# A mixture-of-experts kernel: 12 of 32 columns of pair rows summed by identity matmuls on TensorE, low rows scaled on VectorE ahead of the last results, 42 dummy matmuls before the maximum

## The chip, the cores and the metric

The kernel runs on one core of a Trainium2 chip. The metric is the device time of one execution in microseconds (us), the median of several runs. The profile is of one execution, with times counted from the start of its span.

## What is computed

The reference takes 4096 token rows `x` of 256 numbers and returns `x` plus a small quantised layer applied to a mixture of 8 experts. Cut to what matters:

```python
xn = rms_w * (x * rsqrt(mean(x * x) + EPS))
gate_w = softmax(xn @ wg_W + wg_b + (cond @ gg_W + gg_b))
cw = the two largest gate_w of each token, 0 for the other experts
h1 = relu(x @ W1[e] + b1[e]); h2 = relu(h1 @ W2[e] + b2[e]); out_e = h2 @ W3[e] + b3[e]
moe = sum over e of out_e * cw[e]
i_scale = max(abs(moe)) / 127                     # over all tokens
q = clip(round(moe / i_scale), -128, 127)
x + (q @ sign_weights.T) * w_scale * i_scale + bias
```

The maximum over all tokens stands between the two layers: nothing of the second can be rounded before the last row of the first is there.

## The kernel before

**Experts.** Each token has two experts, the one with the lower and the one with the higher number. The tokens are sorted by expert into tiles of 256 (here 35 of them). In `turn`, which `turns` repeats on every engine, a tile's rows are gathered by GpSimd, transposed on TensorE, run through three layers (each float32 operand split into a rounded fp32r part and a rest), and the results get their bias on VectorE (L961, `y_both`) and are scattered by GpSimd (L528) to `pair_rows` in HBM: a token's row from its lower expert in the first 4096 rows, that from its higher one behind. The turns overlap: the results of tile n - 1 (`results`) come in the turn of tile n. A last turn (`last=True`) has only the results of the last tile. In it TensorE fills the wait for the last hidden layer with ten dummies, `keep_busy(10)`; a dummy is a float32 matmul of `ident` with itself, 128 columns, whose result nobody reads (L1051).

**Pair rows.** All 4096 tokens lie in SBUF as 32 columns of 128 tokens, 256 numbers wide. SyncE loads the low rows in four quarters of 8 columns (`y_low`, L415) once all tiles of lower experts are scattered, and the high rows in four quarters (`y_high`, L421) as the tiles of the last expert land; the fourth quarter waits for the last scatter. A token's output is `w0 * low + w1 * high`, with the weights in `pair_w`. ScalarE scales all 32 low columns (L673). VectorE takes the high columns of three quarters, `scalar_tensor_tensor` per column (L1005), which multiplies by `w1` and adds the scaled low column. The fourth quarter is scaled by ScalarE (L679) and added by GpSimd in one instruction (L561). VectorE reduces each quarter to its largest magnitude per partition (L1010), then the four to one (L1011).

**Maximum.** TensorE waits for `high_scaled`, runs `keep_busy(22)`, transposes the 128 maxima (L1241), VectorE reduces them to one (L1013), TensorE spreads it to all partitions (L1243), and VectorE computes the scales (L1015 to L1018).

**Second layer.** Eight groups of four columns. Each is rounded in `y_high`, by ScalarE for groups 1, 4 and 6 (`BY_ACT`, L685) and by VectorE for the others (L1025), of which three run ahead of the first result and one behind each of the next groups' results (`AHEAD = 3`). TensorE transposes the 16 bit halves (L1256), ScalarE copies them out of PSUM (L694), TensorE multiplies (L1270), VectorE adds scale and `x` in two halves of 512 columns (L1035), and SyncE stores 512 KB per group (L426), all with waits on `ffn_done`, `qT_ready` and `res_ready`. Each engine works its instructions strictly in program order, with a wait holding back all behind it; the order is written by hand.

```python
for n in range(4):
    wait_scatters(2 + n if n < 3 else 1)
    sp.dma_start(quarter(y_high, n), token_rows(pair_rows, T, n)).then_inc(high_in[n], 16)
```

## Time and profile before

| | us |
|---|---|
| median of 3 runs | 527.16 (526.34 to 527.33) |
| the profiled execution's own time | 527.65 |
| its span | 525.8 |
| TensorE busy | 489.7 (93% of the span) |
| VectorE busy | 304.6 (58%) |
| ScalarE busy | 307.8 (59%) |
| GpSimd busy | 225.3 (43%) |

A span is what the profiler saw of an execution; the time of a run includes a little around it (1.85 us here). A busy share says nothing of which engine is waited for at the end of the kernel; the timelines and the chain of waits do. A line such as `L1005 SCALAR_TENSOR_TENSOR stage<-stage,pair_w,room` names the code line, the operation and the memory written and read; `y_high` lies in `stage`, `y_low` and `x_res` in `room`, and PSUM is `bank`. A float32 matmul is two records in the trace.

### The profile page before, as it was taken

The page shows a single profiled execution, that of the slowest core. Times are in us where ns is not written, and L with a number is a line of the kernel's source. Part 1 is how long each engine was busy: PE and PEld are TensorE (multiplying, and loading weights), DVE is VectorE, ACT ScalarE, POOL GpSimd, SP SyncE. Part 2 cuts the span into 40 slices and gives each one's busy share as a digit, 9 for nine tenths or more (in the row PEclk, how much of TensorE's full clock was granted, in tenths as well). Part 3 has the DMA queues.
Part 4 walks back from the last instruction along what each step waited for, and adds up shares of the span by engine and source line. Part 5 has one row for each costly group of instructions (what it writes and reads, how often), then busy time and mean ns, then how long its engine had stood idle before and what let it go on. Part 6 is the DMA issues. An engine that isn't in the chain of part 4 may idle for free.

```text
span 525.8 us, 12238 instructions
## 1 busy us (share of the span) xinstructions
PE 489.7 (93%) x4043; PEld 469.1 (89%) x4044; DVE 304.6 (58%) x479; ACT 307.8 (59%) x578; POOL 225.3 (43%) x351
## 2 busy tenths in 40 slices
PE   8997999899999999999999999999999999994374
PEld 5357999899999999999999999999999999993363
DVE  2487854584447735844477435844774763435876
ACT  4844544674548547754576447754875754449353
POOL 5003331674446544643456444644554553433300
PEclk9997999999999999999999999999999999998589
DMA  7862269415111511151114211151111147553218
GB/s 274 320 242 68 73 225 353 166 50 209 40 40 50 203 46 40 50 209 40 40 40 172 83 45 40 50 209 40 40 40 49 51 127 241 163 131 103 80 41 280
DMA packets 28741, 62.62 MB, mean 119 GB/s; under 512 B 3120, under 2 KB 20016, under 8 KB 27184
## 3 DMA queue, kind: packets, MB, share of 16 engines
q1 hardware_dynamic: 21248, 42.03, 22.5%
q0 software_dynamic: 6912, 18.88, 11.4%
q10 hardware_dynamic: 560, 1.44, 0.8%
q8 instruction: 11, 0.18, 0.1%
q14 instruction: 10, 0.08, 0.0%
HBM read 44.78 MB, written 13.37 MB: 111 GB/s over the span
## 4 chain that ended last, share of the span: by engine, by line
PE 81%; DMA 6%; DVE 5%; ACT 3%; issue 2%; SPq 1%; POOL 1%; DVEq 0%; ACTq 0%; POOLq 0%
PE bank L1176 18%; PE bank L1180 17%; PE bank L1177 17%; PE bank L1205 6%; PE bank L1206 6%; PE bank L1207 6%; PE bank L1051 4%; PE bank L1190 3%; DMA room<-in_x 2%; PE bank L1068 2%; SPq L397 1%; DMA rows<-in_x,take_now 1%; DMA stage<-pair_rows 1%; DMA pair_rows<-y_both,put_now 1%; DVE room L1035 1%
## 5 line engine op out<-in xcount | busy, mean ns | idle before, releaser
L636 ACT ACTIVATE bank<-bank,packed_sb 128x256 f32<-128x256 f32 x280 | 113.6, 445 | 168.1 <-PE bank L1180 155.5
L1176 PE MATMUL bank<-h1T_rounded,ring 128*128 128x256 f32 x560 | 139.3, 282 | 1.1 <-DVE h1T_rest L934 1.1
L1177 PE MATMUL bank<-h1T_rounded,ring 128*128 128x256 f32 x560 | 139.0, 281 | 0.0
L528 POOL DMA_INDIRECT pair_rows<-y_both,put_now x70 | 89.0, 1272 | 54.2 <-DVE y_both L961 26.9
L1176 PEld LDWEIGHTS bank<-h1T_rounded,ring 128*128 128x128 f32 x560 | 105.5, 188 | 1.7 <-issue 1.5
L1177 PEld LDWEIGHTS bank<-h1T_rounded,ring 128*128 128x128 f32 x560 | 105.3, 188 | 0.0
L934 DVE TENSOR_TENSOR h2T_rest<-bank,h2T_rounded 128x512 fp32r<-128x512 f32 x70 | 47.6, 688 | 99.4 <-ACT h2T_rounded L639 98.6
L1180 PE MATMUL bank<-h1T_rest,ring 128*128 128x256 f32 x560 | 89.3, 281 | 0.0
L512 POOL DMA_INDIRECT rows<-in_x,take_now x72 | 71.3, 990 | 41.2 <-POOL take_now L508 30.2
L1205 PE MATMUL bank<-ring,h2T_rounded 128*128 128x256 f32 (+1 forms) x280 | 81.9, 292 | 0.0
L934 DVE TENSOR_TENSOR h1T_rest<-bank,h1T_rounded 128x512 fp32r<-128x512 f32 x70 | 48.3, 691 | 57.3 <-ACT h1T_rounded L639 57.3
L1206 PE MATMUL bank<-ring,h2T_rounded 128*128 128x256 f32 (+1 forms) x280 | 78.9, 282 | 0.0
L1207 PE MATMUL bank<-ring,h2T_rest 128*128 128x256 f32 (+1 forms) x280 | 78.8, 282 | 0.0
L1180 PEld LDWEIGHTS bank<-h1T_rest,ring 128*128 128x128 f32 x560 | 76.2, 188 | 0.0
L1176 PE MATMUL bank<-xt_rounded,ring 128*128 128x256 f32 x280 | 73.7, 285 | 1.8 <-DVE ring L945 1.8
L1177 PE MATMUL bank<-xt_rounded,ring 128*128 128x256 f32 x280 | 73.4, 284 | 0.0
L945 DVE TENSOR_TENSOR ring<-stage,ring 128x1024 fp32r<-128x1024 f32 x56 | 66.1, 1242 | 7.3 <-ACT ring L654 6.8
L508 POOL COPY take_now<-take_row 128x1 int32 (+1 forms) x72 | 11.1, 185 | 117.9 <-PE bank L1190 112.7
L654 ACT ACTIVATE ring<-stage 128x1024 fp32r x56 | 54.6, 1047 | 5.1 <-issue 5.1
L1180 PE MATMUL bank<-xt_rest,ring 128*128 128x256 f32 x280 | 56.7, 284 | 0.0
L1176 PEld LDWEIGHTS bank<-xt_rounded,ring 128*128 128x128 f32 x280 | 53.3, 190 | 2.2 <-issue 2.2
L1177 PEld LDWEIGHTS bank<-xt_rounded,ring 128*128 128x128 f32 x280 | 53.4, 191 | 0.0
(199 smaller groups left out, 734.7 us busy)
## 6 DMA issues: line engine op xcount, KB each, us to landing
stage<-in_w SPq DMA_DIRECT2D x7, 2048.0 KB, 7.4
slot<-in_xT SPq DMA_DIRECT2D x8, 512.0 KB, 9.3
ring<-ring SPq DMA_DIRECT2D x4, 1024.0 KB, 5.0
room<-in_x SPq DMA_DIRECT2D x8, 512.0 KB, 8.3
room<-pair_rows SPq DMA_DIRECT2D x4, 1024.0 KB, 5.5
stage<-pair_rows SPq DMA_DIRECT2D x4, 1024.0 KB, 5.4
out<-room SPq DMA_DIRECT2D x8, 512.0 KB, 4.4
stage<-in_w SPq DMA_DIRECT2D x4, 512.0 KB, 12.1
```

The lines of the kernel that those rows point to most:

```text
L512: nc.gpsimd.indirect_dma_start(rows[h][:, :], None, x, bass.IndirectOffsetOnAxis(ap=take_now[h][:, 0:1].bitcast(U32), axis=0)).then_inc(ga ...
L528: nc.gpsimd.indirect_dma_start(pair_rows, bass.IndirectOffsetOnAxis(ap=put_now[h][:, 0:1].bitcast(U32), axis=0), y[h][:, :], None).then_in ...
L636: last = nc.scalar.activation(part, part, ACT.Relu, bias=bias[:, bass.ds(e * MK + (2 * b + m), 1)])
L654: nc.scalar.activation(ring[:, side_at(1 - n % 2, k)], stage[:, bass.ds(stage_at(done, k), CH)], ACT.Copy).then_inc(chunks_rounded, 1)
L934: V.tensor_tensor(dst[1][:, col], psum[b][:, :], dst[0][:, col].bitcast(F32), ALU.subtract).then_inc(ready, 1)
L945: V.tensor_tensor(ring[:, rest], stage[:, bass.ds(stage_at(done, k), CH)], ring[:, rounded].bitcast(F32), ALU.subtract).then_inc(chunks_do ...
L1176: PE.matmul(dst, rounded, part, start=(k == 0), stop=False)
L1177: PE.matmul(dst, rest, part, start=False, stop=False)
L1180: last = PE.matmul(dst, rounded, src[1][:, k * TW:(k + 1) * TW], start=False, stop=(k == chunks - 1))
L1205: PE.matmul(dst, part[0], rounded, start=(k == 0), stop=False)
L1206: PE.matmul(dst, part[0], rest, start=False, stop=False)
L1207: last = PE.matmul(dst, part[1], rounded, start=False, stop=(k == MK - 1))
```

## The change

- **TensorE** adds 12 of the 32 columns of pair rows, in six pairs (`SUMMED`: columns 0 to 7 and 20 to 23): for each pair it multiplies `ident` with the scaled low pair and then with the scaled high pair, both float32 of 512 columns, into one PSUM bank. ScalarE copies the sum back to `y_high` (`copy_sum`). The dummies after them are 42 instead of 22, and no longer wait for the last quarter.
- **VectorE** scales the low rows of quarters 1 and 3 (`scale_low`, 16 instructions), in the last turn and ahead of the last tile's bias add. It combines quarters 1 and 3 and half of quarter 2, and its order of reductions is new.
- **ScalarE** scales low quarters 0 and 2, and the 12 high columns that TensorE sums.
- **GpSimd** adds no pair rows; its two last bias adds to `x_res` move ahead of the last scatter.
- **Second layer.** VectorE rounds all five of its groups before the first result. The last group is stored in two halves, each as its half of the result is ready.

```diff
@@ -211,7 +211,7 @@
-        amax = sb("amax", [P, 4])
+        amax = sb("amax", [P, 5])
...
@@ -229,6 +229,7 @@
+        p_sum = bank[0:4]
...
@@ -289,6 +290,7 @@
+        sum_done = sem("sum_done")
...
@@ -353,6 +355,14 @@
+        def chunks_of(first, end):
+            return slice(first * H, end * H)
...
+        SUMMED = [0, 2, 4, 6, 2 * QC + QC // 2, 2 * QC + QC // 2 + 2]
...
+        def pair_of(ap, n):
+            return ap[:, SUMMED[n] * H:(SUMMED[n] + 2) * H]
...
@@ -421,11 +431,16 @@
-            for g in range(NG):
+            for g in range(NG - 1):
...
-            sp.wait_ge(stored, 16 * NG)
+            for h in range(2):
+                sp.wait_ge(res_ready, NG + h)
+                sp.dma_start(out_v[:, NG - 1, 2 * h:2 * h + 2, :],
+                             group_of(x_res, NG - 1)[:, h * 2 * H:(h + 1) * 2 * H].rearrange("p (c h) -> p c h", c=2)
+                             ).then_inc(stored, 16)
+            sp.wait_ge(stored, 16 * (NG + 1))
...
@@ -546,19 +561,13 @@
-                if later(tile, n, 1):
-                    scatter(tile, n - 1)
...
+                if later(tile, n, 1):
+                    scatter(tile, n - 1)
...
-            pool.wait_ge(low_scaled, 4)
-            pool.wait_ge(high_scaled, 1)
-            last = slice(3 * QC * H, C * H)
-            nc.gpsimd.tensor_tensor(y_high[:, last], y_high[:, last], y_low[:, last], ALU.add).then_inc(high_summed, 1)
...
@@ -666,18 +675,31 @@
+            def scale(rows_of_pairs, k, first, end, done):
+                for c in range(first, end):
+                    part = rows_of_pairs[:, chunks_of(c, c + 1)]
+                    last = nc.scalar.activation(part, part, ACT.Copy, scale=pair_w[:, k, c:c + 1])
+                last.then_inc(done, 1)
...
+            def copy_sum(n):
+                act.wait_ge(sum_done, n + 1)
+                nc.scalar.activation(pair_of(y_high, n), p_sum[n % 4][:, :], ACT.Copy).then_inc(high_summed, 1)
...
+            act.wait_ge(low_in[0], 16)
+            scale(y_low, 0, 0, QC, low_scaled)
+            act.wait_ge(high_in[0], 16)
...
-                act.wait_ge(low_in[n], 16)
-                for c in range(n * QC, (n + 1) * QC):
-                    part = y_low[:, c * H:(c + 1) * H]
-                    last = nc.scalar.activation(part, part, ACT.Copy, scale=pair_w[:, 0, c:c + 1])
-                last.then_inc(low_scaled, 1)
...
-            act.wait_ge(high_in[3], 16)
-            for c in range(3 * QC, C):
-                part = y_high[:, c * H:(c + 1) * H]
-                last = nc.scalar.activation(part, part, ACT.Copy, scale=pair_w[:, 1, c:c + 1])
-            last.then_inc(high_scaled, 1)
+                scale(y_high, 1, 2 * n, 2 * n + 2, high_scaled)
+            act.wait_ge(low_in[2], 16)
+            scale(y_low, 0, 2 * QC, 3 * QC, low_scaled)
+            copy_sum(0)
+            copy_sum(1)
+            act.wait_ge(high_in[2], 16)
+            for n in (4, 5):
+                scale(y_high, 1, SUMMED[n], SUMMED[n] + 2, high_scaled)
+                copy_sum(n - 2)
+            copy_sum(4)
+            copy_sum(5)
...
@@ -951,6 +973,14 @@
+            def scale_low():
+                for n in (1, 3):
+                    dve.wait_ge(low_in[n], 16)
+                    for c in range(n * QC, (n + 1) * QC):
+                        part = y_low[:, chunks_of(c, c + 1)]
+                        last = V.tensor_scalar(part, part, pair_w[:, 0, c:c + 1], None, ALU.mult)
+                step(last)
...
@@ -972,6 +1002,8 @@
+                if last:
+                    scale_low()
...
@@ -995,19 +1027,31 @@
-            for n in range(4):
-                part = slice(n * QC * H, (n + 1) * QC * H)
-                if n < 3:
-                    dve.wait_ge(high_in[n], 16)
-                    dve.wait_ge(low_scaled, n + 1)
-                    for c in range(n * QC, (n + 1) * QC):
-                        col = slice(c * H, (c + 1) * H)
-                        last = V.scalar_tensor_tensor(y_high[:, col], y_high[:, col], pair_w[:, 1, c:c + 1],
-                                                      y_low[:, col], ALU.mult, ALU.add)
-                    step(last)
-                else:
-                    dve.wait_ge(high_summed, 1)
-                step(V.tensor_reduce(amax[:, n:n + 1], y_high[:, part], AX.X, ALU.max, apply_absolute_value=True))
+            def combine(first, end):
+                for c in range(first, end):
+                    col = chunks_of(c, c + 1)
+                    last = V.scalar_tensor_tensor(y_high[:, col], y_high[:, col], pair_w[:, 1, c:c + 1],
+                                                  y_low[:, col], ALU.mult, ALU.add)
+                step(last)
...
+            def largest_of(n, first, end):
+                step(V.tensor_reduce(amax[:, n:n + 1], y_high[:, chunks_of(first, end)], AX.X, ALU.max,
+                                     apply_absolute_value=True))
...
+            dve.wait_ge(high_in[1], 16)
+            combine(QC, 2 * QC)
+            largest_of(1, QC, 2 * QC)
+            dve.wait_ge(high_in[2], 16)
+            dve.wait_ge(low_scaled, 2)
+            combine(2 * QC, 2 * QC + QC // 2)
+            largest_of(2, 2 * QC, 2 * QC + QC // 2)
+            dve.wait_ge(high_summed, 4)
+            largest_of(0, 0, QC)
+            dve.wait_ge(high_in[3], 16)
+            combine(3 * QC, C)
+            dve.wait_ge(high_summed, 6)
+            largest_of(3, 2 * QC + QC // 2, 3 * QC)
+            largest_of(4, 3 * QC, C)
...
@@ -1018,13 +1062,12 @@
-            AHEAD = 3
...
-            for g in mine[:AHEAD]:
+            for g in mine:
...
@@ -1033,9 +1076,8 @@
-                last.then_inc(res_ready, 1)
-                if g + AHEAD < len(mine):
-                    round_group(mine[g + AHEAD])
+                    if h or g == NG - 1:
+                        last.then_inc(res_ready, 1)
...
@@ -1235,8 +1277,15 @@
-            pe.wait_ge(high_scaled, 1)
-            keep_busy(22)
+            for n in range(len(SUMMED)):
+                pe.wait_ge(low_scaled, 1 + n // 4)
+                pe.wait_ge(high_scaled, n + 1)
+                if n >= 4:
+                    pe.wait_ge(high_summed, n - 3)
+                PE.matmul(p_sum[n % 4][:, :], ident[:, :], pair_of(y_low, n), start=True, stop=False)
+                PE.matmul(p_sum[n % 4][:, :], ident[:, :], pair_of(y_high, n), start=False, stop=True
+                          ).then_inc(sum_done, 1)
+            keep_busy(42)
...
```

How the order of instructions moves, at three places. TensorE, from its last result matmul of the last turn to the transpose of the maxima; before:

```order
L1207 MATMUL bank<-ring,h2T_rest 128x256
L1051 MATMUL bank<-ident 128x128 [waits high_scaled]
L1051 MATMUL bank<-ident 128x128 x21
L1241 MATMUL bank<-ident,amax 1x128 [waits amax_ready]
L1243 MATMUL bank<-amax_row,ones 128x1 [waits amax_one]
```

and of the change (the six sums alternate L1285 and L1286; `room` is the low pair, `stage` the high one):

```order
L1249 MATMUL bank<-ring,h2T_rest 128x256
L1285 MATMUL bank<-room,ident 128x512 [waits high_scaled,low_scaled]
L1286 MATMUL bank<-stage,ident 128x512
...
L1285 MATMUL bank<-room,ident 128x512 [waits high_summed,high_scaled,low_scaled]
L1286 MATMUL bank<-stage,ident 128x512
L1093 MATMUL bank<-ident 128x128 x42
L1290 MATMUL bank<-ident,amax 1x128 [waits amax_ready]
L1292 MATMUL bank<-amax_row,ones 128x1 [waits amax_one]
```

Twelve matmuls of 512 columns stand where TensorE waited for the last quarter, and the 42 dummies wait for nothing but the matmuls ahead of them.

VectorE, in the last turn and behind it, up to the small reduction; before:

```order
L961 TENSOR_TENSOR y_both<-bank,b_b 128x512
L1005 SCALAR_TENSOR_TENSOR stage<-stage,pair_w,room 128x256 [waits low_scaled,high_in0]
L1005 SCALAR_TENSOR_TENSOR stage<-stage,pair_w,room 128x256 x7
L1010 TENSOR_REDUCE amax<-stage 128x1 [waits vec_step]
...
L1010 TENSOR_REDUCE amax<-stage 128x1 [waits high_summed,vec_step]
L1011 TENSOR_REDUCE amax<-amax 128x1 [waits vec_step]
```

and of the change:

```order
L981 TENSOR_SCALAR room<-room,pair_w 128x256 [waits low_in1]
L981 TENSOR_SCALAR room<-room,pair_w 128x256 x7
L981 TENSOR_SCALAR room<-room,pair_w 128x256 [waits low_in3]
L981 TENSOR_SCALAR room<-room,pair_w 128x256 x7
...
L991 TENSOR_TENSOR y_both<-bank,b_b 128x512
L1033 SCALAR_TENSOR_TENSOR stage<-stage,pair_w,room 128x256 [waits high_in1]
...
L1038 TENSOR_REDUCE amax<-stage 128x1 [waits high_summed,vec_step]
L1033 SCALAR_TENSOR_TENSOR stage<-stage,pair_w,room 128x256 [waits high_in3,vec_step]
L1033 SCALAR_TENSOR_TENSOR stage<-stage,pair_w,room 128x256 x7
L1038 TENSOR_REDUCE amax<-stage 128x1 [waits high_summed,vec_step]
L1038 TENSOR_REDUCE amax<-stage 128x1 [waits vec_step]
```

The 16 scalings now stand ahead of the bias add that the last scatter waits for, and the last quarter needs VectorE alone.

ScalarE, behind the last turn; before, four times eight L673 and eight L679 behind the load of the last quarter; of the change:

```order
L681 ACTIVATE room<-room,pair_w 128x256 [waits low_in2]
L681 ACTIVATE room<-room,pair_w 128x256 x7
L686 ACTIVATE stage<-bank 128x512 [waits sum_done] x2
L681 ACTIVATE stage<-stage,pair_w 128x256 [waits high_in2]
L681 ACTIVATE stage<-stage,pair_w 128x256
L686 ACTIVATE stage<-bank 128x512 [waits sum_done]
L681 ACTIVATE stage<-stage,pair_w 128x256 x2
L686 ACTIVATE stage<-bank 128x512 [waits sum_done] x3
```

Six copies of sums are new, and nothing of ScalarE's waits for the last quarter.

## Rows read from the trace of the kernel before

**Rows 1.** The page: TensorE's granted clock in 40 slices; shares of the chain.
```profile
PEclk9997999999999999999999999999999999998589
...
PE 81%; DMA 6%; DVE 5%; ACT 3%; issue 2%; SPq 1%; POOL 1%; DVEq 0%; ACTq 0%; POOLq 0%
```

**Rows 2.** Chain that ended last, in order of time: start us, us, what.
```profile
482.90 2.70 DMA pair_rows<-y_both,put_now
...
486.08 5.45 DMA stage<-pair_rows
491.55 3.31 ACT stage L679 x8
494.90 7.51 PE bank L1051 x44
```

**Rows 3.** VectorE's timeline, 458 to 526: start us, us, engine, line, operation, out<-in, count, idle.
```profile
474.02 0.69 DVE L934 TENSOR_TENSOR h2T_rest<-bank,h2T_rounded 128x512 fp32r<-128x512 f32 x1 [2.15 <-ACT h2T_rounded L639]
479.86 0.69 DVE L961 TENSOR_TENSOR y_both<-bank,b_b 128x512 f32<-128x512 f32 x1 [5.15 <-PE bank L1207]
480.47 3.25 DVE L1005 SCALAR_TENSOR_TENSOR stage<-stage,pair_w,room 128x256 f32<-128x256 f32 x8
...
499.63 2.29 DVE L1010 TENSOR_REDUCE amax<-stage 128x1 f32<-128x2048 f32 x1 [2.37 <-POOL stage L561]
501.95 0.16 DVE L1011 TENSOR_REDUCE amax<-amax 128x1 f32<-128x4 f32 x1
...
504.01 2.08 DVE L1025 TENSOR_SCALAR stage<-stage,i_inv 128x1024 f32<-128x1024 f32 x3
508.58 1.41 DVE L1035 SCALAR_TENSOR_TENSOR room<-bank,out_scale,room 128x512 f32<-128x512 f32 x2 [2.49 <-PE bank L1270]
...
512.68 8.28 DVE L1035 SCALAR_TENSOR_TENSOR room<-bank,out_scale,room 128x512 f32<-128x512 f32 x12
```

**Rows 4.** ScalarE's timeline, 458 to 526.
```profile
473.39 0.60 ACT L639 ACTIVATE h2T_rounded<-bank 128x512 fp32r<-128x512 f32 x1
474.24 12.88 ACT L673 ACTIVATE room<-room,pair_w 128x256 f32<-128x256 f32 x32 [0.25 <-issue]
```

**Rows 5.** TensorE's timeline, 460 to 526.
```profile
474.22 2.50 PE L1051 MATMUL bank<-ident 128*128 128x128 f32 x20 [1.81 <-issue]
476.47 0.37 PE L1205 MATMUL bank<-ring,h2T_rounded 128*128 x1
...
479.28 0.28 PE L1207 MATMUL bank<-ring,h2T_rest 128*128 x1
...
502.25 0.27 PE L1241 MATMUL bank<-ident,amax 128*1 128x128 f32 x1
```

**Rows 6.** TensorE's timeline, 24 to 36, while the first expert is split.
```profile
25.30 1.02 PE L1094 MATMUL bank<-stage,ident 128*128 128x512 f32 x2
...
25.73 0.59 PE L1094 MATMUL bank<-stage,ident 128*128 128x512 f32 x1
25.76 0.80 PE L1096 MATMUL bank<-ring,neg_ident 128*128 128x512 f32 x1
...
27.48 1.02 PE L1094 MATMUL bank<-stage,ident 128*128 128x512 f32 x2
```

**Rows 7.** VectorE's groups by form: out<-in, count, busy us, mean ns, idle.
```profile
L1025 DVE TENSOR_SCALAR stage<-stage,i_inv 128x1024 f32<-128x1024 f32 x5 | 3.6, 748 | 0.0
...
L761 DVE TENSOR_SCALAR stage<-fw_sb,thr 128x512 f32<-128x512 f32 x1 | 0.5, 478 | 0.0
```

**Rows 8.** Windows: length, each engine busy, TensorE's granted clock, DMA share, GB/s.
```profile
482.50:483.00 0.50, 0.00 (x0) 0.00 (x0) 0.50 (x3) 0.50 (x2) 0.20 (x2) 0.76 0.00 0
494.90:499.80 4.90, 4.90 (x23) 4.90 (x24) 2.49 (x3) 0.00 (x0) 4.53 (x1) 0.50 0.00 0
...
506.70:510.10 3.40, 3.40 (x21) 2.67 (x22) 1.52 (x3) 2.69 (x3) 0.00 (x0) 0.51 0.00 0
...
515.00:524.00 9.00, 4.24 (x45) 3.36 (x42) 5.83 (x9) 2.62 (x3) 0.00 (x0) 0.98 1.00 339
```

## The prediction

> **What bounds the kernel now.** I read the page's chain first [rows 1]: 81% of it is TensorE, almost all in the expert tiles (two dummy stretches apart), which the change doesn't touch. So I followed the chain in order of time from the last tile's results on [rows 2], where each link is another engine's: VectorE's last bias add, GpSimd's scatter, which lands at 485.6, the load of the last quarter of high rows (issued 486.08, landed 491.53), ScalarE's eight scalings of it, and then a row that says TensorE for 7.51 us. That row is dummy matmuls. What they sit beside is in VectorE's timeline [rows 3]: it is waiting for GpSimd's sum of that quarter (2.37 us idle before 499.63), reduces it for 2.29 us and has the maximum at 501.95 + 0.16 = 502.11. The transpose of the maximum starts at 502.25 [rows 5], just when the last dummies end. So from 491.53 on the path is scale, add on GpSimd, reduce: 10.6 us for a quarter of the rows. After the maximum, the first rounding is at 504.01 and the first result group waits until 508.58 [rows 3]. I call 504.01 R. The end then is not VectorE's: in the windows [rows 8] the DMA engines are full from 515 to 524 at 339 GB/s, so a 512 KB store takes 524 KB / 339 = 1.55 us and eight take 12.4 us.
>
> **The change, part by part.**
>
> *The last quarter.* GpSimd's add goes; VectorE combines the quarter itself as soon as it has landed. Eight combines take 3.25 us, a reduction of 2048 columns 2.29 us [rows 3]. A reduction of 1024 columns has no row; half of 2.29 is 1.15, and a fixed part makes it a little more: I put it at 1.2 us. VectorE after its bias add: combine quarter 1 from 480.47 to 483.7, reduce to 486.05; half of quarter 2 (four combines 1.65) to 487.7, reduce to 488.95; quarter 0, summed by TensorE, reduce to 491.25; last quarter from 491.55 to 494.8; the half summed by TensorE to 496.05; last quarter's reduction to 498.35; the small reduction ends at 498.55. Before it ended at 502.11: 3.6 us earlier, if nothing below is late.
>
> *Scaling 16 columns on VectorE ahead of the last results.* It stands between 474.71, the end of the last h2T_rest, and 479.86, the bias add, where VectorE idles 5.15 us [rows 3]. The page has this form only at 1024 columns (0.748 us) and 512 (0.478) [rows 7]; the step of 0.27 us per 512 columns gives 0.34 for one of 256. In a chain they overlap: three roundings take 2.08 [rows 3], so the two ahead of the last take 0.67 each, 0.08 less than one alone. I take 0.26 each, 4.2 us for 16, end near 479.0, and 0.35 for the register load behind it. That is 0.5 us before the results are there, so it costs nothing; behind it wait the bias add, the scatter and all the rest of the chain. Bounds: 16 x 0.25 = 4.0 (nothing), and at the combine's 0.41 (3.25 / 8) 6.5 us, which with the load ends at 481.6 and makes all of it 1.7 us late. The rows that are of the same form decide for 0.26.
>
> *ScalarE.* It scales 8 low, 8 high, 8 low columns (24 x 0.403 = 9.7 us from 474.24 [rows 4]) to 483.9, then copies sums out of PSUM at the 0.60 of its copy of 128x512 [rows 4]: two to 485.1, two columns to 485.9, a copy to 486.5, two columns to 487.3, a copy to 487.9. That is the fourth, for which VectorE waits at 488.95: 1.05 us to spare. The last two copies wait for TensorE's sums (below) until about 490.4; VectorE needs them at 494.8. GpSimd's two bias adds move ahead of its scatter, where it waits for VectorE anyway.
>
> *The sums on TensorE.* Six pairs of columns, each two float32 matmuls of 512 columns, so 12 matmuls. The nearest rows are those that split the first expert [rows 6]: one such matmul is two records, at 25.30 and 25.73, so 0.43 us apart, and two rounds, each with one fp32r matmul behind it, take 2.18 us (25.30 to 27.48), 1.09 each. Two records of 0.43 leave 0.23 for the fp32r one, which fits 0.12 for its form of 256 columns (24 starts from 476.47 to 479.28 [rows 5]). Hence 0.86 us a matmul, 1.72 a sum. The upper bound is 1.09, a whole round; the lower one 0.46, by which the recorded start of the fp32r matmul follows (25.30 to 25.76). I take 0.86, since the records of the same form give it.
> The Trainium skill (FP8 and Floating Point Precision, TensorE Precision Notes) says that true FP32 takes four passes through the array; at 512 columns and 2.4 GHz that is an estimate of 0.85 us, with which this case's 0.43 per record agrees, and which speaks against the lower bound and so against the change: with 0.46 the sums would be done early, with 0.85 they are not.
> Results end at 479.4, the low columns of quarter 0 are scaled at 477.5 and the high pairs from 478.3 on, so the sums run back to back: 479.4 + 12 x 0.86 = 489.7. The fifth needs high columns scaled at 485.9; it starts at 486.3, no wait.
>
> *42 dummies.* Ten of them (20 records) take 474.22 to 476.47 [rows 5], 0.225 us each; 42 take 9.45 us. From 489.7 they end at 499.2. But the maximum is there at 498.55, and the transpose stands behind them on TensorE's queue. So it starts at 499.25, not at 498.7: 0.55 us of the gain goes back, and 502.25 - 499.25 = **3.0 us** is left. R becomes 501.0.
>
> *After the maximum.* VectorE rounds all five of its groups first: 5 x 0.69 = 3.5 us from R, over before the first result (R + 4.57 now), so nothing is later. Its two roundings between results (0.7 each) go. With TensorE and ScalarE as they are now, result groups would be ready at R + 6.0, 8.1, 9.5, 10.9, 12.9, 14.3, 15.7, 17.1 (the fifth waits for ScalarE, which rounds group 6 first); now R + 10.05 is the third. The stores are what ends, so what counts is the largest of ready minus 1.55 per store ahead: 6.95 now (10.05 - 3.1), 6.7 then (12.9 - 6.2). That is 0.25 us. It is more only if TensorE's granted clock is at its upper level there: it was 0.51 from 506.7 to 510.1 [rows 8], 1.2 of 2.4 GHz, after the stretch in which TensorE mostly waited for the maximum and the roundings. At the upper level the first group is ready at R + 5.0 and the largest term is about 5.4: 1.55 us. TensorE is as idle behind the maximum as before, so I take 0.3, near the low end. The last group's halved store saves nothing: the DMA engines have a backlog by then.
>
> *Sum.* 3.0 + 0.3 = 3.3 us. The profiled execution took 527.65, so 524.35; it lies 0.49 above the median of the runs, so the median becomes 527.16 - 3.3 = **523.9 us**.
>
> **Rivals.**
> 1. *Upper clock in the tail*, or the f32 sums cheaper: 3.0 to 3.6 plus 1.55 gives 4.6 to 5.2, a time of 522.0 to 522.6. For it: dummies end right before the transpose. Against: the same light load was followed by the lower level in the profile.
> 2. *The clock falls at the dummies.* If the sums are at the lower bound, TensorE has done four by 483.2 and waits until 486. After 479.4 it idled and the clock had fallen by 482.8 (0.76 in the half us from 482.5); at the restart it stayed at 0.50 for 4.9 us [rows 8]. Such a stretch over the dummies costs 2.45 us: they would end near 500.3 and 1.9 are left: 525.0.
> 3. *The scaling on VectorE runs at the combine's rate*: 1.7 us late, maximum at 500.25: 502.11 - 500.25 = 1.9 left plus 0.3: 525.0.
> 4. *Slower than before: TensorE's chain of sums and dummies becomes the bound.* It has 502.25 - 499.25 = 3.0 us in hand against before, and loses half of every us at 1.2 GHz. It decides from 6.0 us at the lower level between 479 and 499 (6.6 with the tail's 0.3). If all of it ran there, 19.8 us would be 39.6: 547. A likelier case is the level from 486 on, 13.2 us of work made 26: 10 us slower, 537. Against it: TensorE works without a gap from the expert tiles through the sums, and the page's clock row has 9 in every slice of them [rows 1].
> 5. *The gain is hidden* by something that the trace doesn't show, such as instruction fetch for the longer TensorE program or a store that starts no earlier: 0 to 1 us left, 526.2 to 527.2.
>
> **Chances.** A measurement of this kernel can tell about 0.2% (1.05 us) from nothing. Forecast 0.50 (523.2 to 524.7); rival 1 0.20; rivals 2 and 3 together 0.16; rival 5 0.08; rival 4 0.06. Faster needs 526.1 or less: the first three and some of rival 5, 0.88; same 0.07; slower 0.05, rival 4 but for its mildest cases. The range takes in the forecast, rival 1 down to 521.8 and rivals 2 and 3 up to 525.8; what it leaves out is rivals 4 and 5 and a little at each end.
>
> **What would show it.** Right: the last VectorE reduction starts near 496.05 and the small one near 498.4, no GpSimd row behind the scatter, sums in 24 records from 479.4 to 489.7 with no gap, dummies to 499.2, the transpose of the maximum waiting for them and not for the maximum. The bias add still at 479.86. Wrong: a bias add later than 480.2 (rival 3), records of the sums less than 0.43 us apart or a gap before the fifth sum (rival 2), a granted clock under 1.00 between 480 and 499 (rivals 2, 4), VectorE idle for more than 0.5 us before quarter 0's reduction, stores that leave gaps after the first.

## The result, and the profile after

The change takes 524.22 us (median of 5 runs, 523.77 to 524.61) against 527.16 in the runs of before beside it: a ratio of 0.9949, 95% interval 0.9926 to 0.9971, so 1.5 to 3.9 us faster. Forecast was 523.9. The profiled execution took 523.77 (span 522.0), 3.88 us less than that of before, where 3.3 were forecast.

The page of the changed kernel; its chain, in order of time; and VectorE's timeline:

```profile
PEclk9997999999999999999999999999999999999989
...
PE 80%; DVE 7%; DMA 6%; issue 3%; ACT 2%; SPq 1%; POOL 1%; DVEq 0%; POOLq 0%; ACTq 0%
```

```profile
482.76 2.69 DMA pair_rows<-y_both,put_now
...
485.92 6.85 DMA stage<-pair_rows
...
499.94 0.28 PE bank L1290
```

```profile
479.70 0.69 DVE L991 TENSOR_TENSOR y_both<-bank,b_b 128x512 f32<-128x512 f32 x1 [1.33 <-PE bank L1249]
...
487.62 3.54 DVE L1038 TENSOR_REDUCE amax<-stage 128x1 f32<-128x1024 f32 x2
492.86 3.26 DVE L1033 SCALAR_TENSOR_TENSOR stage<-stage,pair_w,room 128x256 f32<-128x256 f32 x8 [1.70 <-DMA stage<-pair_rows]
496.15 3.54 DVE L1038 TENSOR_REDUCE amax<-stage 128x1 f32<-128x1024 f32 x2
499.73 0.16 DVE L1055 TENSOR_REDUCE amax<-amax 128x1 f32<-128x5 f32 x1
...
501.69 3.40 DVE L1068 TENSOR_SCALAR stage<-stage,i_inv 128x1024 f32<-128x1024 f32 x5
506.25 1.41 DVE L1078 SCALAR_TENSOR_TENSOR room<-bank,out_scale,room 128x512 f32<-128x512 f32 x2 [1.16 <-PE bank L1319]
```

The granted clock has a 9 in every slice of the sums, and one 8 is left near the end [rows 1]. GpSimd's row between the load and the last reduction is gone [rows 3]: VectorE's last combination starts at 492.86, 0.09 us after the load has landed, and the small reduction at 499.73, where before had it at 501.95. That is 2.2 us, not the 3.0 of the forecast, and the chain names why: the load took 6.85 us, not 5.45 [rows 2], and VectorE idled 1.70 us for it. (The load is 1.4 us longer; the hold by the dummies, forecast at 0.55, falls away in return, and 0.8 is lost.)

The 16 scalings, in VectorE's groups by form, and TensorE's timeline:

```profile
L981 DVE TENSOR_SCALAR room<-room,pair_w 128x256 f32<-128x256 f32 x16 | 4.3, 344 | 0.1
```

```profile
479.23 1.02 PE L1285 MATMUL bank<-room,ident 128*128 128x512 f32 x2
480.09 1.02 PE L1286 MATMUL bank<-stage,ident 128*128 128x512 f32 x2
...
488.67 1.02 PE L1286 MATMUL bank<-stage,ident 128*128 128x512 f32 x2
489.53 9.54 PE L1093 MATMUL bank<-ident 128*128 128x128 f32 x84
499.94 0.27 PE L1290 MATMUL bank<-ident,amax 128*1 128x128 f32 x1 [0.87 <-DVE amax L1055]
```

The scalings took 4.3 us in all and the bias add behind them started at 479.70 after 1.33 us of idle time for TensorE: hidden, as forecast, but barely. Between the last scaling and the bias add VectorE also loads registers, for which the forecast took 0.35 us. In e7, e10 and e11 (below) the idle time there is 1.11 us and the chain of waits runs through the scalings and that loading and not through TensorE, so 1.1 us is what it takes, and 0.2 us was to spare here. In e7 and e11 the bias add comes 0.74 and 0.79 us after the last result matmul starts, where the other profiles have 0.58 to 0.62: 0.15 and 0.2 us late. The sums start 0.86 us apart, without a gap, and end at 489.53. The dummies end at 499.07, a little *ahead* of the maximum here, so the transpose did not wait for them.

Measured from R, the start of the first rounding (501.69), the span ends 20.3 us later, against 21.8 before (525.8 - 504.01): the tail gave 1.5 us where 0.3 were forecast. R itself is 2.3 us earlier (504.01 - 501.69; the bias add came 0.16 us earlier than before). So one term was too large by 0.7 and another too small by 1.2.

### The profile page after: what moved, and what is told of

The parts are those of the page before. It is cut to its first block, busy times and chain, and to the rows that moved or that the text cites. A ratio compares the mean times of both kernels' runs of the same rounds, so it can differ in the third digit from the quotient of the medians.

```text
span 522.0 us, 12378 instructions
## 1 busy us (share of the span) xinstructions
PE 500.0 (96%) x4107; PEld 474.0 (91%) x4108; DVE 306.4 (59%) x492; ACT 305.8 (59%) x572; POOL 219.4 (42%) x350
## 4 chain that ended last, share of the span: by engine, by line
PE 80%; DVE 7%; DMA 6%; issue 3%; ACT 2%; SPq 1%; POOL 1%; DVEq 0%; POOLq 0%; ACTq 0%
PE bank L1218 18%; PE bank L1222 17%; PE bank L1219 17%; PE bank L1247 6%; PE bank L1248 6%; PE bank L1249 6%; PE bank L1093 3%; PE bank L1232 3%; DMA room<-in_x 2%; PE bank L1110 2%; DMA stage<-pair_rows 1%; DMA pair_rows<-y_both,put_now 1%; DMA rows<-in_x,take_now 1%; SPq L407 1%; DVE room L1078 1%
## 5 line engine op out<-in xcount | busy, mean ns | idle before, releaser
L543 POOL DMA_INDIRECT pair_rows<-y_both,put_now x70 | 90.6, 1294 | 53.8 <-DVE y_both L991 24.8
L1218 PE MATMUL bank<-xt_rounded,ring 128*128 128x256 f32 x280 | 72.9, 282 | 1.7 <-DVE ring L967 1.7
L1219 PE MATMUL bank<-xt_rounded,ring 128*128 128x256 f32 x280 | 72.6, 282 | 0.0
L1218 PEld LDWEIGHTS bank<-xt_rounded,ring 128*128 128x128 f32 x280 | 52.7, 188 | 1.9 <-issue 1.9
L1247 PEld LDWEIGHTS bank<-ring,h2T_rounded 128*128 128x128 f32 x280 | 52.8, 188 | 1.2 <-DVE h2T_rest L956 1.2
```

The source lines that it names most:

```text
L543: nc.gpsimd.indirect_dma_start(pair_rows, bass.IndirectOffsetOnAxis(ap=put_now[h][:, 0:1].bitcast(U32), axis=0), y[h][:, :], None).then_in ...
L1218: PE.matmul(dst, rounded, part, start=(k == 0), stop=False)
L1219: PE.matmul(dst, rest, part, start=False, stop=False)
L1247: PE.matmul(dst, part[0], rounded, start=(k == 0), stop=False)
```

## The experiments

Theory: the maximum comes earlier because VectorE no longer waits for GpSimd, which needs both edits that free it (sums on TensorE, scaling ahead); behind that the load of the last quarter and the dummies set when it is used; the tail's own edits are worth 0.3 us at the lower clock. Rivals: GpSimd's removal alone is what counts, or the new tail, or the dummies through the clock.

The medians carry the scatter of the 480 us ahead of all this: in the 14 profiles the last bias add starts anywhere from 477.7 to 481.2 us, whatever the edit. So I also read three things inside each profile: the time from that bias add's start to R, the load of the last quarter (issue to landing, from the DMA issues), and the time from R to the end of the span, with how long TensorE was at the lower clock (1.2 GHz) between R and 512.

| kernel | median us | ratio to its own runs of before (95%) | bias add to R | load | R to end | lower clock, us |
|---|---|---|---|---|---|---|
| before | 527.16 | | 24.15 | 5.5 | 21.8 | 3.4 |
| the change | 524.22 | 0.9949 (0.9926 to 0.9971) | 21.99 | 6.8 | 20.3 | 3.4 |
| e5 the change again | 522.74 | 0.9926 (0.9904 to 0.9949) | 20.97 | 5.5 | 20.9 | 3.4 |
| e1 22 dummies | 523.70 | 0.9933 (0.9911 to 0.9955) | 21.68 | 6.2 | 21.5 | 6.6 |
| e2 36 dummies | 523.68 | 0.9937 (0.9916 to 0.9959) | 20.62 | 5.5 | 21.6 | 6.8 |
| e6 11 wide dummies | 522.82 | 0.9937 (0.9918 to 0.9956) | 21.03 | 5.4 | 21.3 | 3.4 |
| e9 reduction ahead | 521.72 | 0.9923 (0.9899 to 0.9946) | 20.97 | 6.2 | 19.4 | 0 |
| e3 tail undone | 523.01 | 0.9938 (0.9915 to 0.9960) | 22.18 | 7.0 | 21.0 | 3.4 |
| e4 tail alone | 525.92 | 0.9978 (0.9962 to 0.9995) | 24.55 | 5.4 | 20.9 | 3.4 |
| e7 6 dummies behind | 521.47 | 0.9914 (0.9889 to 0.9939) | 22.23 | 7.1 | 19.4 | 0 |
| e11 e7, tail undone | 522.30 | 0.9929 (0.9909 to 0.9949) | 21.61 | 6.5 | 20.2 | 0 |
| e8 scaling behind | 526.41 | 0.9998 (0.9982 to 1.0014) | 24.66 | 5.4 | 21.1 | 6.2 |
| e12 no sums | 527.28 | 1.0021 (1.0005 to 1.0038) | 25.02 | 5.1 | 22.1 | 6.5 |
| e10 e9, e7, 38 dummies | 519.27 | 0.9871 (0.9850 to 0.9892) | 20.32 | 6.4 | 19.4 | 0 |

(In all 14 profiles the clock falls once more near the end, at 515.2 or later.) e5 is the changed kernel as it is, measured a second time.

### e12 and e8: which part carries the gain

```diff
-            for n in range(len(SUMMED)):            # e12: all twelve sums, six copies
-                ...
-            keep_busy(42)
+            pe.wait_ge(low_scaled, 1)
+            keep_busy(88)
```

e12 leaves the scaling ahead and the new tail in, but VectorE combines all four quarters.

> No sums on TensorE: VectorE combines all four quarters, ScalarE scales only two low quarters, the dummy matmuls (88) end at about the same time as the change's sums and dummies; scaling ahead and the new tail stay. Theory (VectorE's columns set the maximum): twelve columns more on VectorE at 0.41 us each, 4.9 us, put the maximum at about 502.9 in place of 498.6 to 499.9, and the time at 526.0 to 527.3. Rival (what counts is only that GpSimd's additions are gone, which stood in the way on the shared port): VectorE's combinations run faster than before, and the time is 523 to 524.5.

VectorE's timeline of e12:

```profile
479.27 0.69 DVE L976 TENSOR_TENSOR y_both<-bank,b_b 128x512 f32<-128x512 f32 x1 [2.84 <-PE bank L1234]
...
496.71 3.26 DVE L1018 SCALAR_TENSOR_TENSOR stage<-stage,pair_w,room 128x256 f32<-128x256 f32 x8
...
502.32 0.16 DVE L1040 TENSOR_REDUCE amax<-amax 128x1 f32<-128x4 f32 x1
...
504.29 3.40 DVE L1053 TENSOR_SCALAR stage<-stage,i_inv 128x1024 f32<-128x1024 f32 x5
```

VectorE never idles between the bias add and 502.32; four quarters of 5.6 us each put the maximum where the first theory has it. GpSimd's add is gone here too, and the kernel is 0.2% *slower* than before. R comes 0.9 us later behind the bias add (25.02 against 24.15), and R to end is no shorter than before (22.1 against 21.8). That rival falls: taking the quarter from GpSimd gains nothing until twelve columns leave VectorE.

```diff
-                if last:
-                    scale_low()
                 if later(tile, n, 1):
                     results(tile, n - 1)
+                if last:
+                    scale_low()
```

> The changed kernel with VectorE's 16 scalings behind the last bias add instead of ahead of it. Theory A: the bias add, the scatter and the load stay, but VectorE's combines and reductions start 4.3 us later, and the wait for the load of 0.3 to 1.9 us takes only that much of it; the maximum is 2.4 to 4.0 us later and the kernel about 3 us slower than the change: 526.5 to 528, as slow as before. Rival (VectorE is not what is waited for): under 1 us slower.

VectorE's and GpSimd's timelines of e8:

```profile
479.20 0.69 DVE L991 TENSOR_TENSOR y_both<-bank,b_b 128x512 f32<-128x512 f32 x1 [5.10 <-PE bank L1249]
479.81 4.29 DVE L981 TENSOR_SCALAR room<-room,pair_w 128x256 f32<-128x256 f32 x16
...
495.02 3.26 DVE L1033 SCALAR_TENSOR_TENSOR stage<-stage,pair_w,room 128x256 f32<-128x256 f32 x8
...
503.86 3.40 DVE L1068 TENSOR_SCALAR stage<-stage,i_inv 128x1024 f32<-128x1024 f32 x5
```

```profile
480.76 3.45 POOL L543 DMA_INDIRECT pair_rows<-y_both,put_now  x1 [6.96 <-DVE y_both L991]
484.51 0.97 POOL L543 DMA_INDIRECT pair_rows<-y_both,put_now  x1 [0.30 <-issue]
```

Behind the bias add the 16 scalings stand on the path: bias add to R is 24.66 against 20.97 of e5, 3.7 us more, which is near their 4.29 less the 0.35 of idle time and the 0.33 of hold that they use up. With that all of the gain is gone (0.9998). GpSimd's first row, 3.45 us for issuing a scatter, was not expected; see the last section. It is not what cost the time: the load behind it landed at 492.8 and VectorE came to it at 495.02.

### e1, e2, e6, e9: the load, the dummies and the maximum

```diff
-            keep_busy(42)
+            keep_busy(22)      # e1; e2: keep_busy(36)
```

> The change with 22 dummies instead of 42. They then end near 489.5 + 4.95 = 494.5, and TensorE has nothing until the maximum near 498.6 (or 499.9 if the fourth quarter's load takes 6.85 us again). Theory A (dummies that end at 499.0 hold back a maximum that is ready at 498.5 when the load takes 5.4 us): the maximum's transpose follows the small reduction by under 0.1 us, and 0 to 0.5 us is gained ahead of it; but TensorE idles for over 4 us, so its granted clock falls to its lower level before the first result groups and stays there longer: the first result group is ready later than the 4.57 us behind the first rounding that both profiles show, by 0 to 1 us. Sum: -0.5 to +1 us against the changed kernel's 524.2. Theory B (the dummies' number matters to the clock alone): +0.5 to +1.5 us, 524.7 to 525.7.

> The change with 36 dummies. They end near 489.5 + 36 x 0.225 = 497.6, under 1 us ahead of the maximum even with the shortest load. Theory A: 0 to 0.5 us faster than the changed kernel, according to how often the load takes 5.4 us; the clock is as with 42. Theory B (only the clock counts): the same within 0.3 us. The fourth quarter's load, 5.45 us before and 6.85 us in the changed kernel's profile: if that is chance, it takes 5.3 to 6.9 us here; if it comes from the change, 6.8 or more.

> The changed kernel once more, unchanged. What is looked at is the load of the fourth quarter. Theory F (a 16 KB packet of the instruction queue that falls inside the load holds one of the 16 DMA engines and makes the whole load late): the load takes over 6 us if such a packet lies between its issue and its landing, and 5.3 to 5.6 if not; three profiles had it inside (6.85, 6.24, 7.04 us) and three not (5.45, 5.46, 5.45). Rival G (VectorE, ScalarE or TensorE working on the same memory slows it): over 6 us with or without the packet. Time 523.0 to 524.5.

VectorE's timeline of e5, where the load took 5.5 us:

```profile
479.65 0.69 DVE L991 TENSOR_TENSOR y_both<-bank,b_b 128x512 f32<-128x512 f32 x1 [2.75 <-PE bank L1249]
...
491.45 3.25 DVE L1033 SCALAR_TENSOR_TENSOR stage<-stage,pair_w,room 128x256 f32<-128x256 f32 x8 [0.35 <-DMA stage<-pair_rows]
...
498.32 0.16 DVE L1055 TENSOR_REDUCE amax<-amax 128x1 f32<-128x5 f32 x1
499.17 0.28 DVE L1057 TENSOR_REDUCE amax_row<-bank 1x1 f32<-1x128 f32 x1 [0.69 <-PE bank L1290]
```

Here VectorE waits 0.35 us for the load (forecast 0.3), the small reduction is over at 498.48, and the next reduction follows 0.69 us later; in the kernel after and in e2 that idle time is 0.36. So the dummies of e5 hold the transpose by 0.33 us, and the chain that ended last runs through TensorE's sums and dummies from 479.35 to 499.02. With 36 of them (e2) the hold is gone and bias add to R is 0.35 us shorter. Yet neither e2 nor e1 is faster than e5: in their profiles the clock fell 0.3 us behind R (e2, 502.05) or before the maximum (e1, 497.4, after dummies that ended near 494) and stayed low for over 6 us of the tail, which then took 21.5 to 21.6 us. What the hold gives back, the clock took there. The profile of e2 is of its slowest run, with the lowest mean clock of the six (525.12 us and 0.983; the others 522.86 to 524.20 us and 0.985 to 0.988), so how often 36 dummies lose the clock isn't shown.

```diff
-            keep_busy(42)
+            for _ in range(11):
+                PE.matmul(p_t0[:, :], ident[:, :], pair_of(y_low, 0), start=True, stop=True)
```

> The changed kernel with 11 dummies of 512 columns (0.86 us each, 9.46 us together) in place of 42 of 128 columns (9.45 us): the same work, 22 pairs of records instead of 84. Theory F with the fetch being for TensorE's own long run of dummies: fewer instructions, the 16 KB packet moves out of the load or falls away, the load takes 5.4 us, the maximum is ready near 18.9 us after the last bias add and the dummies hold the transpose by 0.5 us; 0.5 to 1 us faster than the changed kernel. If the packet still lies in the load, it is not the dummies' fetch; same time. Rival G: load over 6 us, same time.

Eleven float32 matmuls of 512 columns instead (9.61 us) hold the transpose by 0.46 us, and the lower clock still comes for 3.4 us: the form of the dummies makes no difference that can be measured.

```diff
-            dve.wait_ge(high_in[3], 16)
-            combine(3 * QC, C)
             dve.wait_ge(high_summed, 6)
             largest_of(3, 2 * QC + QC // 2, 3 * QC)
+            dve.wait_ge(high_in[3], 16)
+            combine(3 * QC, C)
```

> The change, with VectorE reducing the half quarter that TensorE summed (0.61 us) ahead of its wait for the last upper quarter. Theory (the maximum waits for the 1 MB load of that quarter, and the reduction fills part of the idle time before it): where that load takes about 6.9 us, VectorE's idle time before the last combination is 1.7 us and the maximum comes 0.6 us earlier; where it takes 5.45 us, idle time is about 0.3 us and the maximum comes at most 0.3 us earlier, and the dummy matmuls then hold the transposes for all of it. Time 522.2 to 522.7 beside 522.74 to 524.22 for the change itself. Rival (ScalarE's last copy, not the load, is what the reduction must wait for): the wait on the copies comes before the load has landed, the combination starts late by what the copy is late, and the time is the same or up to 0.5 us longer.

VectorE's timeline of e9:

```profile
487.49 4.79 DVE L1038 TENSOR_REDUCE amax<-stage 128x1 f32<-128x1024 f32 x3
492.32 3.26 DVE L1033 SCALAR_TENSOR_TENSOR stage<-stage,pair_w,room 128x256 f32<-128x256 f32 x8
...
497.94 0.16 DVE L1055 TENSOR_REDUCE amax<-amax 128x1 f32<-128x5 f32 x1
499.09 0.28 DVE L1057 TENSOR_REDUCE amax_row<-bank 1x1 f32<-1x128 f32 x1 [1.00 <-PE bank L1290]
```

The load took 6.2 us, and VectorE didn't idle for it: three reductions stand back to back ahead of the last combination. The maximum was there at 498.10, 18.53 us behind the bias add's start (e5: 18.83), but the next reduction waited 1.00 us, 0.64 of it for the 42 dummies. So the edit covers a load of up to 6.5 us (the reductions end at 492.28, the load was issued at 485.79; one of 7.1, as in e7, would still be waited for by an estimated 0.6), and shows its worth only with fewer dummies (e10).

### Why the load was late

The DMA queues of the kernel after, from 485.5 to 493.2, and of e5, from 485.5 to 491.7 (packets, MB, share):

```profile
DMA packets 1042, 1.07 MB, mean 139 GB/s; under 512 B 16, under 2 KB 1040, under 8 KB 1040
...
q1 hardware_dynamic: 1040, 1.05, 47.7%
q8 instruction: 1, 0.02, 0.8%
q14 instruction: 1, 0.01, 0.5%
...
stage<-pair_rows SPq DMA_DIRECT2D x1, 1024.0 KB, 6.8
```

```profile
DMA packets 1041, 1.06 MB, mean 170 GB/s; under 512 B 16, under 2 KB 1040, under 8 KB 1040
...
q1 hardware_dynamic: 1040, 1.05, 52.6%
q14 instruction: 1, 0.01, 0.3%
...
stage<-pair_rows SPq DMA_DIRECT2D x1, 1024.0 KB, 5.5
```

The same kernel, one time with a packet of instructions of 16 KB on queue q8 (the page has 11 in 0.18 MB) inside the load, from 489.47 to 490.44, and one time without. The data begin to move 1.03 to 1.05 us after the issue. A packet of 8 KB on q14, which starts 0.04 to 0.4 us ahead of the data, is there in both and in all other profiles. Over all 14 profiles it is clean: with the 16 KB packet beside moving data the load took 6.2 to 7.1 us (after, e1, e3, e7, e9, e10, e11); where it came earlier or later, 5.1 to 5.5 (before, e2, e4, e5, e6, e8, e12). In e8 and e2 it ended just ahead of the first data, 0.96 and 0.25 us behind the issue, and did no harm. Bias add to R is 1.0 us longer with it in the kernel after than without it in e5 (21.99 against 20.97).

The load's own packets say how. Of the 1040 on q1, 16 are under 512 B and come at the load's end. In the seven quick loads the last of the 16 ends within 0.15 us of the last but one; in the seven late ones it comes 0.55 to 1.45 us behind it. I read this as 16 parts of the load, of which one is late and the other 15 are not. Queue q1 of e7, whose 16 KB packet runs from 489.12 to 490.13, from 484.2 to 489.2, from 489.2 to 490.1 (all queues), and from 490.1 to 490.3:

```profile
q1 hardware_dynamic: 1038, 1.05, 65.5%
```

```profile
DMA packets 0, 0.00 MB, mean 0 GB/s; under 512 B 0, under 2 KB 0, under 8 KB 0
```

```profile
q1 hardware_dynamic: 2, 0.00, 4.7%
```

All but two of the 1040 packets have started by 489.2; the last two start when the packet of instructions has ended, and the load lands at 491.31. In e3 the last one ends at 490.03 and the instructions at 490.02. No run puts the packet in by hand, so that it *causes* the delay is read from this order, not from an edit; when it comes differs between executions of one kernel.

### e3, e4, e7, e11: the tail

```diff
+            for g in mine[:3]:                      # e3: the old tail in the change
-            for g in mine:                          # e4: the new tail in before
...
+                if g + 3 < len(mine):
+                    round_group(mine[g + 3])
```

> The change with the second layer as before: VectorE rounds three groups ahead and two behind results, the last group is stored in one piece. Theory A (the sum of the prediction): all but 0.25 us of the gain stays, about 0.3 us slower than the changed kernel, 524.5. Rival (a part of the gain that I ascribed to the earlier maximum is the tail's): 1 us or more slower, 525.2 or more. In the trace the third result group is ready 10.05 us behind the first rounding as in the kernel before, instead of 9.5.

> The kernel before with the new second layer alone: all five groups rounded ahead, the last group stored in halves. No sums on TensorE, no scaling on VectorE, GpSimd's add as before. Theory A: 0.25 us faster than before, not to be told from no change, 526.9. Rival (the tail is worth 1 us or more): 526.2 or less. If it and the kernel with the old tail add up, their differences sum to the change's 2.9 us.

By e4 the new tail alone is worth 0.22% (0.05 to 0.38), about 1.2 us, where the forecast had 0.3; by e3 beside e5 it is anywhere from nothing to about 2 us, since the intervals overlap. In the profiles the low stretch doesn't lie at the same place as in the partner (R + 3.1 in e4, R + 2.6 before; R + 1.5 in e3, R + 3.1 in e5).

It does in e3 and the kernel after (R + 1.5 to R + 4.9 in both), and R to end is 21.0 and 20.3. So the tail's edits give 0.7 us at the lower clock too. The other 0.8 of the 1.5 (21.8 before, 21.0 in e3, both with the old tail) is not theirs. It goes with an earlier low stretch, and with the last packets of the last store, which before still trickle from 524.3 to 525.1. The trickle isn't the old tail's: e12 has it with the new one, e3 and e11 with the old one don't.

```diff
             ... ones32[0:1, :], amax_row[:, :], start=True, stop=True).then_inc(amax_all, 1)
+            keep_busy(6)
```

> The changed kernel with six more dummies (1.35 us at 2.4 GHz) between the spreading of the maximum and the first transposes, where TensorE idles 1.54 us in every profile. Theory C (TensorE's light work behind the maximum makes the granted clock fall before the first result groups; the fall costs about 1 us there): the clock is 1.00 through the second layer in more of the executions, the first result group is ready 5.0 us behind the first rounding instead of 5.97, up to 1 us faster, 523.2. If the clock falls nevertheless, the dummies themselves may end up to 1.2 us late (2.65 us at 1.2 GHz) and the kernel is 0 to 1 us slower than the change.

> The tail's two edits undone (rounding three groups ahead, one whole last store), with the 6 dummy matmuls that kept the clock at 1.00. Theory of the prediction (the fifth group's rounding stands in ScalarE's line and costs 0.8 us at the upper clock, 0.25 us at the lower): 522.0 to 522.3 beside 521.47 with the new tail. Rival (the output's transfers set the end, and ScalarE's order costs nothing): 521.3 to 521.7, no difference that can be measured.

Windows of the kernel after (R = 501.69), and of e7 (R = 500.23):

```profile
503.60:506.60 3.00, 2.45 (x16) 1.75 (x15) 1.84 (x4) 2.80 (x3) 0.00 (x0) 0.50 0.00 0
506.60:509.00 2.40, 2.40 (x29) 2.16 (x27) 2.24 (x4) 1.84 (x2) 0.00 (x0) 1.00 0.16 54
```

```profile
503.60:506.60 3.00, 2.68 (x33) 2.34 (x32) 2.68 (x5) 3.00 (x4) 0.00 (x0) 1.00 0.09 32
506.60:509.00 2.40, 2.22 (x29) 1.92 (x26) 1.99 (x4) 2.40 (x4) 0.00 (x0) 1.00 1.04 343
```

The kernel after was at 0.50 from 503.2 to 506.6, after a stretch in which TensorE mostly waited (for the maximum, the scales and the first rounding); e7, with 1.5 us of dummies in that stretch, did not fall, and its stores fill the DMA queues from 506.6 on. All three kernels with the 6 dummies kept 1.00 until 512 at least; of the eleven profiles without them one did (e9). R to end is 19.4 us in e7, e9 and e10, and 20.3 to 21.6 where the clock fell (new tail, but for e12): the low stretch goes with 0.9 us or more. e7's ratio is 0.9914 beside 0.9926 for e5, though, and those intervals overlap: that the 6 dummies make the median smaller is not shown by e7 alone.

e10 and e11 have R at 499.28 and 499.29 and an undisturbed clock until 512: windows of e10, new tail, and e11, old tail:

```profile
506.00:508.00 2.00, 1.87 (x25) 1.60 (x23) 1.85 (x3) 2.00 (x3) 0.00 (x0) 1.00 1.00 342
508.00:510.00 2.00, 1.80 (x21) 1.67 (x22) 1.59 (x4) 1.42 (x3) 0.00 (x0) 1.00 0.98 321
```

```profile
506.00:508.00 2.00, 2.00 (x26) 1.62 (x23) 2.00 (x4) 2.00 (x3) 0.00 (x0) 1.00 0.79 266
508.00:510.00 2.00, 1.50 (x19) 1.40 (x19) 2.00 (x4) 1.18 (x2) 0.00 (x0) 1.00 0.79 266
```

With the old tail the DMA engines stand idle for a fifth of 506 to 510; with the new one they are full from 506 on. R to end is 19.4 against 20.2: **0.8 us** for the tail's edits at the upper clock. What else differs between the two lies ahead of R, and R is the same. e7, which differs from e11 in the tail's edits alone, has 19.4 as well, and a median 0.8 us below e11's (521.47, 522.30; by the ratios 0.9914 and 0.9929, whose intervals overlap).

### e10: the three small edits together

```diff
 (e9, and)
-            keep_busy(42)
+            keep_busy(38)
 (and e7's keep_busy(6))
```

> The three small edits that the runs so far speak for, together: the reduction ahead of the last wait, 38 dummy matmuls in the place of 42, and 6 dummy matmuls behind the spreading of the maximum. Theory: the transposes follow VectorE's last reduction by 0.36 us with no hold (0.3 us earlier than with 42), the granted clock stays at 1.00 through the tail, and the time is 520.8 to 521.3, 0.2 to 0.6 us below the kernel with the 6 dummies alone (521.47). Rival (the tail ends with the output's transfers, which have a pace of their own): the earlier maximum shows in the time less than in full, 521.3 to 521.7.

VectorE's timeline of e10:

```profile
478.96 0.69 DVE L991 TENSOR_TENSOR y_both<-bank,b_b 128x512 f32<-128x512 f32 x1 [1.11 <-PE bank L1249]
...
491.71 3.26 DVE L1033 SCALAR_TENSOR_TENSOR stage<-stage,pair_w,room 128x256 f32<-128x256 f32 x8
...
497.84 0.28 DVE L1057 TENSOR_REDUCE amax_row<-bank 1x1 f32<-1x128 f32 x1 [0.36 <-PE bank L1290]
...
499.28 3.40 DVE L1068 TENSOR_SCALAR stage<-stage,i_inv 128x1024 f32<-128x1024 f32 x5
```

519.27 us, 0.9871 of before: it is 2.4 and 3.0 us faster than e9 (521.72) and e11 (522.30), which have the same runs of before beside them, and the fastest kernel of all. VectorE has no idle time from the bias add to the small reduction. Bias add to R is 20.32 although the load took 6.4 us, the transpose isn't held (0.36), and R to end is 19.4. These explain 0.65 us against e9 and 2.1 to 2.6 against the two profiles of the change; by the ratios it is 0.55 to 0.78% (2.9 to 4.1 us) better than the change. The median is 1.5 us below the lower end of what was expected. Of that, 1.1 is not the kernel's: before itself took 525.64 us here and 526.76 beside e7, from which the expectation was worked out. The profile (of the slowest of its five runs, 520.41, with the lowest mean clock, 0.992 against 0.994 and 0.995) doesn't show the rest, nor what makes up the 1.8 us against e9 beyond the 0.65: that stays open.

## Why the prediction was right, and where it wasn't

- *The maximum.* Right in each piece: reduction of 1024 columns 1.22 us (1.2), scalings 0.27 each (0.26) and hidden, sums 0.86 a matmul and done at 489.5 (489.7), ScalarE's copies in time, dummies 9.54 us (9.45), bias add at 479.70 (479.86). One piece was mis-sized without harm to the sum: the loading of registers behind the scalings, 1.1 us and not 0.35, which leaves 0.2 us to spare in place of 0.5. In e5 the last combination starts 0.10 us before the forecast 491.55. **What failed is the load at 5.45 us**, taken over from a single row [rows 2]. It is 5.1 to 5.5 or 6.2 to 7.1, and the profile after had the second: bias add to R is 2.2 us shorter than before (24.15, 21.99), 0.8 less than the 3.0. In e5, with the short load, it is 3.2. The text had instruction fetch among the things that might hide the gain (rival 5), as a whole and not as a term of 1.0 us that comes in half of the profiles.
- *The hold by the dummies.* Forecast 0.55; measured 0.33, 0.46 and 0.64 where the load was short or the reduction moved (e5, e6, e9), nothing where the load was late.
- *The tail.* **"TensorE is as idle behind the maximum as before, so I take 0.3"** mis-sized this term: 1.5 in the profile, 1.2 (0.3 to 2.0) from e4, of which the edits' own part is 0.7 at the lower clock (after and e3) and 0.8 at the upper (e10 and e11). The step set the low stretch at the same place behind R as before. It was not: R + 2.65 to R + 6.05 before, R + 1.5 to R + 4.9 after. The first store is issued at R + 6.0 in both, as the text had it, but the fifth, which by the forecast's rule sets the end, at R + 12.4 and not at R + 12.9; in e5, where the stretch lies at R + 3.1, it is at R + 13.0. And the stores' last bytes, which trickled until 525.1 before, didn't do so after.
- *The sum* was right (523.9 against 524.22, the changed kernel again 522.74) because both errors are near 1 us and of opposite sign, which is luck: nothing ties a late load to a tail that gains more. With the short load (e5) the kernel is 4.0 us faster than the runs of before beside it, not 3.3.
- *Rivals.* The upper clock in the tail (1) came in e9 by itself and in e7, e10 and e11 with the 6 dummies; at 519.3 to 522.3 us. The fall at the dummies (2), scalings at the combine's rate (3) and TensorE slowing the kernel down at the lower clock (4) did not come: the clock was 1.00 from 478 to 503 and the sums had no gap. TensorE's chain is the last one in e5, e6 and e9, at the upper clock, by the hold of 0.3 to 0.6 us. (Rival 4's 547 should be 544: it leaves out the 3.0 us that TensorE has in hand.) But e8 and e12 show how near the other side is: either edit undone gives 1.00.

## What to carry to other kernels

Where an engine's work is handed to others, count the columns that stay on the engine at the end: here neither the scaling ahead without the sums (e12) nor the sums with the scaling behind the bias add (e8) gained anything, and together they gave 3 us. A load's duration from one row is one sample; work that needs no load belongs ahead of the wait for it, since that hides a late one. And where dummies stand counts: six right behind the maximum, in time in which TensorE idled, went with the upper clock in all three profiles that had them, while those ahead of the transpose held it up by 0.3 to 0.6 us.

## What the runs showed of the hardware

- **Scalings on VectorE held up GpSimd's scatter.** In e8 the instruction that issues the scatter takes 3.45 us and ends at 484.21, 0.11 us after the last of VectorE's scalings (479.81 to 484.10); beside VectorE's two-input combinations it takes 1.19 us (1.18 to 1.19 in the kernel after and in every other experiment). The scalings read one SBUF tile and write it; the combinations read two. The Trainium skill (SBUF — State Buffer, Who interferes with whom) says that a `tensor_scalar` in a 2-port mode takes the port pair that VectorE shares with GpSimd, and GpSimd, which writes the scatter's descriptors, is blocked until it is released; this agrees with the 3.45 us, though the trace doesn't name the mode. The page gives the block for one instruction, and here the scatter was held across what was left of a chain of 16. It cost nothing in e8, but in a kernel that waits for that scatter it would: a second reason for the place ahead of the bias add, argued from this one row.
- **A packet of 16 KB of instructions beside the moving data of a 1 MB load goes with 0.8 to 1.6 us** on its landing (6.2 to 7.1 us against 5.45), in 7 of 14 profiles, and there the last of the load's 16 small packets ends 0.55 to 1.45 us behind the last but one (at most 0.15 in the other 7). Packets that end before the data start, or come after them, go with nothing.
- **The clock at a like load isn't fixed**: e9 and the change run the same instructions behind the maximum, and one kept 1.00, the other had 3.4 us at 0.50. The six runs of e9 have a mean clock of 0.986 to 0.992, and the two lowest are the two slowest (522.72 and 523.82, the others 521.77 at most).
